# A two-layer message-passing kernel: node norms and node matmuls moved from their own phases into the edge phases

### What does this kernel compute?

```
x = _layernorm(x + _L0_gnn_ref(x, node_vec1, edge_attr_4, edge_attr_8, ..., src, dst), axis=-1)
x = _layernorm(x + _L1_gnn_ref(x, node_vec1, src, dst, edge_attr_4, edge_attr_16, ...), axis=-1)

gs = f_s[edge_src]                         # inside a round: gather by source
mid0 = w0 * gs * y0[:, None]               # w0: edge network
seg = lambda x: jax.ops.segment_sum(x, edge_dst, num_segments=N) * inv
```

### What does the change do?

The node phase between the layers and the phase after layer 1 are taken out. In their place each edge phase handles blocks of 256 nodes (two tiles), one block per four groups, two rounds of four groups behind the loads. Per block: SyncE loads the acc rows (and, in layer 0, base rows that were first spilled to DRAM), VectorE adds and takes moments, ScalarE takes the root and normalizes. In layer 0 TensorE then transposes (4) and multiplies (4), ScalarE evacuates and stores f, VectorE makes the new base; in layer 1 ScalarE stores the output. The last two blocks of a layer follow its last group. Both hidden layers of the edge network share one PSUM bank, which frees a bank for the blocks. GpSimd does no node work between or after the layers. The check that chooses between the fast and the general edge code also tests that a block's acc rows are complete when it is loaded.

```diff
-SPAN_STEPS = 12
+SPAN_STEPS = 15
+PAIR = 2
+BLOCKS = NT // PAIR
+READY = UNROLL + 2
+LATE = 2
...
+TAIL = (Block(BLOCKS - 2, 1, (5, 4, 7)), Block(BLOCKS - 1, 2, (3, 0, 1)))
+def block_at(g, lag, c):
+    if g.c % UNROLL != c:
+        return None
+    if g.j is not None:
+        return Block(g.j - lag)
+    i = g.c // UNROLL - lag
+    return Block(i) if 0 <= i < BLOCKS - 2 else None
+def all_blocks(eng, body):
...
+        def store_base(sp, k):
+            cols = slice(k * CH, (k + 1) * CH)
+            sp.dma_start(base0_v[:, cols, :], base[:, cols, :]).then_inc(nb[0]["base_out"], 16)
+        def load_block(sp, l, blk):
+            n = nb[l]
+            if blk.reused():
+                sp.wait_ge(n["variance"], blk.i)
+                sp.sem_inc(s["tick"], 1)
+            sp.dma_start(mine(rows_in, blk), block_rows(acc_b[l], blk)).then_inc(n[f"in{blk.slot}"], 16)
+            if l == 0:
+                if blk.first():
+                    sp.wait_ge(n["base_out"], 16 * CHUNKS)
+                sp.dma_start(own_in[:, blk.slot], block_rows(base0_b, blk)).then_inc(n[f"in{blk.slot}"], 16)
...
+                if L.deep and g.j is None and g.c == UNROLL:
+                    load_attr_b(sp)
+                    sp.wait_ge(n0["base"], CHUNKS)
+                if L.deep and g.j is None and UNROLL <= g.c < UNROLL + CHUNKS // 2:
+                    store_base(sp, 2 * (g.c - UNROLL))
+                    store_base(sp, 2 * (g.c - UNROLL) + 1)
                 if g.j is not None or g.c >= STORE_LAG:
                     store(g.plus(-STORE_LAG))
-            for c in range(2 * UNROLL):
+                blk = block_at(g, LATE, 3)
...
+            for c in range((LATE + 1) * UNROLL):
                 body(G(None, c))
-            with sp.Fori(2, GROUPS // UNROLL) as j:
...
         def edge_sp_general(sp, L):
             e = es[L.n]
             _, n = turns(L.deep)
+            if L.deep:
...
-            def help_sums(i, b):
-                pool.wait_ge(n2[f"in{b}"], i * 8 + 16)
-                if reused(i):
-                    pool.wait_ge(n2["made"], i + (b - 1))
-                last, k = slice(CH - HELPED, CH), bass.ds((i + b) * CH + (CH - HELPED), HELPED)
-                nc.gpsimd.tensor_tensor(resid[:, b, last, :], rows_in[:, b, last, 0:D],
-                                        attr[:, k].unsqueeze(2).to_broadcast([P, HELPED, D]), ALU.mult).then_inc(n2["helped"], 1)
-                pool.wait_ge(n2["helped"], i * 2 + (2 * b + 1))
-                nc.gpsimd.tensor_tensor(resid[:, b, last, :], resid[:, b, last, :], base[:, k, :],
-                                        ALU.add).then_inc(n2["helped"], 1)
-            chunks(pool, help_sums)
+            for b in range(2):
+                pool.wait_ge(n0[f"out{b}"], 16 * (CHUNKS // 2))
+            choose(pool, edge_pool, edge_pool_general, layers[0])
+            pool.wait_ge(nb[0]["out"], 16 * BLOCKS)
+            choose(pool, edge_pool, edge_pool_general, layers[1])
         def narrow(ps, c):
...
@@ -547,6 +614,50 @@
         def activate(L, out, ps, fan_in):
             return nc.scalar.activation(out, ps[:, :], L.func, scale=fan_in ** -0.5)
+        def block_root(act, l, blk):
+            n = nb[l]
+            act.wait_ge(n["variance"], blk.i + 1)
+            nc.scalar.activation(mine(std, blk), mine(std, blk), ACT.Sqrt).then_inc(n["rooted"], 1)
+        def block_normalize(act, l, blk):
+            n, out, rows = nb[l], mine(xn, blk), mine(resid, blk)
+            if blk.reused():
+                if l == 0:
...
+            for j in range(PAIR):
+                col = PAIR * blk.slot + j
+                last = nc.scalar.activation(out[:, j, :], rows[:, j, :], ACT.Identity,
+                                            bias=shift[:, 0, col:col + 1], scale=rstd[:, 0, col:col + 1])
+            last.then_inc(n["normed"], 1)
+            if l == 1:
+                act.wait_ge(n["normed"], blk.i + 1)
+                act.sem_inc(s["tick"], 1)
+                act.dma_start(block_rows(out_b, blk), out).then_inc(n["out"], 16)
+        def block_turned(act, blk):
+            n, ps = nb[0], bank[blk.banks[0]]
+            act.wait_ge(n["transposed"], blk.i + 1)
+            nc.scalar.activation(turned2(blk)[0:DX, :, :], ps[0:DX, 2 * P:4 * P].rearrange("p (j n) -> p j n", j=PAIR), ACT.Copy)
+            nc.scalar.activation(turned1(blk), ps[:, 0:2 * P].rearrange("p (j n) -> p j n", j=PAIR),
+                                 ACT.Copy).then_inc(n["turned"], 1)
+        def block_scaled(act, blk, j):
+            n, ps, out = nb[0], bank[blk.banks[1 + j]], two[:, 0, blk.slot]
+            if j == 0 and blk.reused():
+                act.wait_ge(n["out"], blk.i * 16)
+            act.wait_ge(n["base"], blk.i * PAIR + (j + 1))
+            nc.scalar.activation(out[:, j, :], ps[:, 0:D], ACT.Copy, scale=attr_b[:, blk.tile(j)]).then_inc(n["made"], 1)
+            if j == PAIR - 1:
+                act.wait_ge(n["made"], blk.i * PAIR + PAIR)
+                act.sem_inc(s["tick"], 1)
+                act.dma_start(block_rows(f1_b, blk), out).then_inc(n["out"], 16)
         def edge_act(act, L):
             e = es[L.n]
...
+                    before = block_at(g, LATE + 1, 0)
+                    if before:
+                        block_turned(act, before)
+                    for j in range(PAIR):
+                        before = block_at(g, LATE + 1, 1 + j)
+                        if before:
+                            block_scaled(act, before, j)
+                blk = block_at(g, LATE, 2)
+                if blk:
+                    block_root(act, L.n, blk)
+                blk = block_at(g, LATE, 3)
+                if blk:
...
                 hidden2(G(None, 0))
-            groups(act, body)
-            last = G(None, GROUPS - 1)
+            groups(act, body, LATE + 2)
+            last, before = G(None, GROUPS - 1), Block(BLOCKS - 3)
             evac(last)
+            if L.deep:
+                block_turned(act, before)
             zrows(last)
+            if L.deep:
+                block_scaled(act, before, 0)
             zsums(last)
+            if L.deep:
+                block_scaled(act, before, 1)
+            for blk in TAIL:
+                block_root(act, L.n, blk)
+            for blk in TAIL:
+                block_normalize(act, L.n, blk)
+            if L.deep:
+                for blk in TAIL:
+                    block_turned(act, blk)
+                for blk in TAIL:
+                    for j in range(PAIR):
+                        block_scaled(act, blk, j)
         def edge_act_general(act, L):
             e = es[L.n]
...
+                return mm(hid_ps[:, :], wh1[:, :], ea_parts[:, b, :])
+            return mm(hid_ps[:, :], wt[L.n][:, W_H1:W_H2], ea[:, b, :])
+        def block_turn(pe, blk):
+            n, ps, rows = nb[0], bank[blk.banks[0]], mine(xn, blk)
+            pe.wait_ge(n["normed"], blk.i + 1)
+            if blk.reused():
+                pe.wait_ge(n["made"], blk.i * PAIR)
+                pe.wait_ge(n["base"], blk.i * PAIR)
+            for j in range(PAIR):
+                nc.tensor.transpose(ps[0:DX, (2 + j) * P:(3 + j) * P], rows[:, j, 0:DX], c_(C_IDENT, P))
+                last = nc.tensor.transpose(ps[:, j * P:(j + 1) * P], rows[:, j, DX:D], c_(C_IDENT, P))
+            last.then_inc(n["transposed"], 1)
+        def block_mm(pe, blk, j):
+            n, ps, w = nb[0], bank[blk.banks[1 + j]][:, 0:2 * D].rearrange("p (a n) -> p a n", a=2), wt[1]
+            if j == 0:
+                pe.wait_ge(n["turned"], blk.i + 1)
+            elif blk.banks[1] == blk.banks[2]:
+                pe.wait_ge(n["made"], blk.i * PAIR + 1)
+                pe.wait_ge(n["base"], blk.i * PAIR + 1)
+            mm(ps[:, :, 0:DX], turned2(blk)[0:DX, j, :], w[0:DX, W_N2:W_N2 + 2 * DX].rearrange("p (a n) -> p a n", a=2))
+            mm(ps[:, :, DX:D], turned1(blk)[:, j, :],
+               w[:, W_N1:W_N2].rearrange("p (a n) -> p a n", a=2)).then_inc(n["psum"], 1)
         def edge_pe(pe, L):
             e = es[L.n]
...
                     if q == PAIRS - 1 and g.has(2):
                         hidden1(g.plus(2))
+                    if L.deep and q == 0:
+                        before = block_at(g, LATE + 1, 0)
+                        if before:
+                            block_turn(pe, before)
+                    if L.deep and q == 1:
+                        for j in range(PAIR):
+                            before = block_at(g, LATE + 1, 1 + j)
+                            if before:
+                                block_mm(pe, before, j)
...
             hidden1(G(None, 1))
             edge_weights(G(None, 0), 0)
-            groups(pe, body)
-            last = G(None, GROUPS - 1)
+            groups(pe, body, LATE + 2 if L.deep else 1)
+            last, before = G(None, GROUPS - 1), Block(BLOCKS - 3)
+            if L.deep:
+                block_turn(pe, before)
             projection(last)
```

(229 more changed lines are left out.)

218 lines of the change are left out of this document (71 added, 147 removed).

### What does the profiler show before the change?

One profiled execution on the slowest core, in us unless ns is written; L12 is line 12 of the kernel. 1 busy time (PEld: TensorE's weight loads), 2 busy tenths in 40 slices (PEclk: granted clock), 3 DMA queues, 4 the chain that ended last, 5 costly groups with the idle time before them and its releaser, 6 DMA issues.

```text
span 4440.1 us, 85829 instructions
## 1 busy us (share of the span) xinstructions
PE 3762.0 (85%) x21014; PEld 2857.0 (64%) x21208; DVE 2714.7 (61%) x9078; ACT 1434.9 (32%) x4373; POOL 3184.9 (72%) x3210
## 2 busy tenths in 40 slices
PE   6689898988888989888788889898888889899980
PEld 3467666766666667666556666676666666666760
DVE  7565565565565556565585666666666666666657
ACT  5233333333333333333272222222222222222224
POOL 3677777777777777777437777777777777777763
PEclk9799999999999999999898999999999999999995
DMA  9433333333333333333243333333333333333334
GB/s 344 117 86 87 86 87 86 88 86 86 88 86 86 87 84 88 86 85 87 73 130 78 82 83 81 83 82 83 83 83 82 82 82 82 83 83 82 82 75 147
DMA packets 412988, 416.03 MB, mean 94 GB/s; under 512 B 176528, under 2 KB 347024, under 8 KB 412944
## 3 DMA queue, kind: packets, MB, share of 16 engines
q0 software_dynamic: 150528, 257.10, 23.7%
q1 hardware_dynamic: 234144, 131.84, 10.7%
q10 hardware_dynamic: 28272, 26.60, 1.8%
HBM read 349.21 MB, written 66.03 MB: 94 GB/s over the span
## 4 chain that ended last, share of the span: by engine, by line
POOL 54%; issue 24%; DMA 9%; DVE 6%; PE 3%; ACT 1%; SPq 1%; POOLq 0%; DVEq 0%; ACTq 0%
POOL gath L431 54%; DMA gath<-f,ints 5%; PE bank L722 3%; DMA ysb<-in_y 2%; DMA xn<-in_ea 1%; DVE prod L944 1%; DVE prod L941 1%; ACT two L652 1%; DVE stats L1120 1%; DVE prod L947 1%; SPq L306 1%; DVE gath L1237 0%; DVE resid L1110 0%; DVE std L1126 0%; DMA weights<-in_w 0%
## 5 line engine op out<-in xcount | busy, mean ns | idle before, releaser
L431 POOL DMA_INDIRECT gath<-f,ints x3136 | 3067.4, 978 | 976.1 <-issue 942.6
L722 PEld LDWEIGHTS bank<-sel,prod 128*128 128x128 f32 x12544 | 1677.7, 199 | 1080.1 <-DVE prod L947 740.4
L722 PE MATMUL bank<-sel,prod 128*128 128x64 f32 x12544 | 1691.2, 280 | 458.3 <-DVE prod L947 437.2
L722 PE MATMUL bank<-weights,h 128*128 128x384 f32 x3136 | 1364.1, 518 | 10.5 <-issue 0.4
L941 DVE TENSOR_TENSOR prod<-bank,gath 128x256 f32<-128x256 f32 x1568 | 661.8, 422 | 600.9 <-PE bank L722 517.6
L928 DVE TENSOR_TENSOR gy<-gath,ysb 128x768 f32<-128x768 f32 x392 | 376.5, 960 | 1010.1 <-DMA gath<-f,ints 1010.1
L722 PEld LDWEIGHTS bank<-weights,h 128*128 128x128 f32 x3136 | 551.3, 198 | 217.8 <-issue 169.7
L944 DVE TENSOR_TENSOR prod<-bank,gath 128x192 f32<-128x192 f32 x1568 | 545.5, 348 | 0.0
L533 ACT ACTIVATE zB<-bank 96x128 f32<-96x128 f32 (+1 forms) x784 | 213.8, 273 | 1000.8 <-PE bank L722 992.1
L548 ACT ACTIVATE h<-bank 128x512 f32<-128x512 f32 x588 | 351.4, 598 | 485.1 <-PE bank L722 465.9
L592 ACT ACTIVATE zsum<-bank 128x161 f32<-128x161 f32 x392 | 120.1, 306 | 997.0 <-PE bank L722 990.4
(11 more groups left out here) (85 smaller groups left out, 2254.6 us busy)
## 6 DMA issues: line engine op xcount, KB each, us to landing
gath<-f,ints POOLq DMA_INDIRECT x3136
acc<-zsum SPq DMA_DIRECT2D x392, 80.5 KB, 2.2
ea_parts<-parts SPq DMA_DIRECT2D x392, 48.0 KB
rows_in<-acc SPq DMA_DIRECT2D x28, 563.5 KB, 3.6
f<-two ACTq DMA_DIRECT2D x28, 560.0 KB, 3.8
ea<-in_ea SPq DMA_DIRECT2D x196, 64.0 KB
parts<-gath SPq DMA_DIRECT2D x14, 672.0 KB, 7.3
rows_in<-in_x SPq DMA_DIRECT2D x14, 560.0 KB, 7.0
```

The costliest lines, as they stand in the source:

```text
L431: nc.gpsimd.indirect_dma_start(g_out, None, f_dram[l][:, :], bass.IndirectOffsetOnAxis(ap=idx, axis=0)).then_inc(done, 16)
L722: return nc.tensor.matmul(out, lhsT, rhs, start=start, stop=stop)
```

### How long did it take before?

| what | value |
|---|---|
| median of 3 runs | 4410.04 us (4397.48 to 4412.91) |
| span of the profiled execution | 4440.1 us |
| TensorE matmul (PE) busy | 3762.0 us, 85% |
| GpSimd (POOL) busy | 3184.9 us, 72% |
| VectorE (DVE) busy | 2714.7 us, 61% |
| ScalarE (ACT) busy | 1434.9 us, 32% |
| chain that ended last | POOL 54%, issue 24%, DMA 9%, DVE 6%, PE 3% |

### Did it help?

Run time went down by 3.7%.

The kernel after takes 4247.01 us (median of 4 runs, 4237.63 to 4252.40), the kernel before 4411.46 us (4 runs, 4397.48 to 4412.91). The ratio is 0.9628, with a 95% interval of 0.9609 to 0.9647: 164 us less.

The account below looks back on a forecast made before the run. The prediction took GpSimd's gathers to bound the edge phases, with TensorE the next limit. From 4410 us it took 186 us and added 20 us, giving 4244 us; it predicted 4245 us, 4200 to 4310 us 8 times in 10.

Parts of the forecast that it names:

- The two stretches: Between the layers and at the end, where no gather runs: shortening both was to remove 106 + 80 = 186 us.
- the other terms, put at 20 us: In the edge phases: stalls between engines, the spill of base and more DMA traffic were to add some 20 us.
- The edge loops are bound by the issue of gathers: Edge phases: GpSimd busy or issuing 766.7 + 226.5 of 1000 us; a group takes eight gathers, 10.4 us.
- The gap between the layers falls from 130 to 24 us, the end from 97 to 17 us: Between layers and at the end: only the last two blocks' handling stays, removing 106 + 80 = 186 us.
- The block work fits in TensorE's idle time: Edge phases: a block adds 3 us of TensorE (layer 0 only) per four groups, against 4.6 us idle.
- Stalls between the engines, the spill of base and the DMA traffic cost 20 us: In the edge phases, beside the gathers: these may cost some 20 us in all.
- The strongest way to a slower kernel: Edge loops: 0.6 us more per group, 235 us over 392 groups, giving 4459 us; slower by over 0.5%: chance 0.05.

### Why was the prediction right?

The forecast was 4245 us, and 4247 us were measured. The main cause is that the node work between the layers and after layer 1 no longer stands by itself: from the last gather of layer 0 to the first of layer 1 the trace has 48.1 us where it had 158.9 us, and from the last gather to the end 37.8 us where it had 124.0 us, 197 us less in sum. The same work inside the edge loops costs some 15 us, which the intervals do not tell from nothing: with it left out there, and the gaps as short, the kernel took 4224.85 us, a ratio to the kernel before of 0.9593 (0.9563 to 0.9623), where the full change has 0.9628 (0.9609 to 0.9647).

That the forecast came within 2 us is in part luck. The two stretches gave 197 us and not 186, and taken from the 4411 us of the kernel before that would be 4214 us; the other terms, put at 20 us, took 33 us. The two errors, 11 and 13 us, nearly cancel.

*The edge loops are bound by the issue of gathers.* Right, and shown by cutting the gathers: with six gathers per group in place of eight the kernel before fell from 4399.83 us to 3744.63 us, and the chain that ended last went from 54% GpSimd to 89% TensorE. (A constant stands for the rows of two tiles in eight there.) The cut takes away the transfers of these gathers with their issue; that it is the issue is read from GpSimd's rows, busy or issuing for 993 of 1000 us in the kernel before and waiting for others for 8 us.

*The gap between the layers falls from 130 to 24 us, the end from 97 to 17 us.* Both were a little better, 21.3 and 11.4 us from the first load after the last store, so 109 + 86 = 195 us were saved instead of 186 us; counted from the last gather it is 197 us.

*The block work fits in TensorE's idle time.* Right in the outcome, and the work was sized about right: a block keeps TensorE busy for 3.3 us, VectorE for 2.9 and ScalarE for 4.5, where 3, 4 and 4 us were forecast. The room was mis-sized. The forecast took TensorE's busy time, 888 us of 1000, and gave it 4.6 us per four groups, that is per block. With six gathers per group the loop of layer 0 of the kernel before ran at 8.7 us per group instead of 2016.8 / 196 = 10.3 us, which is 1.6 us of room per group, 6.4 us per block; the block takes 3.5 us of it. The busy time of matmuls overstated how near TensorE was to its limit. A part of that is its clock: the granted clock was 0.97 in the loop of eight gathers and 1.00 in that of six, and the mean scatter matmul 280 and 271 ns. The Trainium skill, "Perfetto Trace Analysis", section "Identifying the Most-Contended Engine", says that matmul busy time is no good measure of how near a kernel is to the limit, and to use the share of weight loading, beside the matmul work done, instead. These traces agree: weight loads were busy for 676 us of that millisecond, and for 783 us of one where TensorE did set the pace, which leaves 14% of room where the pace had 16% and matmul busy time showed 11%. They do not agree with the reason given there, that pipelined matmuls look smaller in a trace: here the busy time was too long, not too short.

*Stalls between the engines, the spill of base and the DMA traffic cost 20 us.* The size is near: the loops were 26 us longer than in a second trace of the unchanged kernel before, whose span is 4406.0 us. Of stalls the traces show nothing: GpSimd's gathers waited no longer with the block work than without it (399.4 and 399.9 us idle in 1700 us). What grew is the length of the gathers themselves, 975 ns on average against 967 ns, which is 25 us over 3136 of them. Without block work in the loops they took 973 ns, and the loops were still 20 us longer than in that second trace, and 16 us shorter than in the first trace of the same kernel before, where a gather took 978 ns. So executions of the unchanged kernel differ by more than this term. What lengthens gathers in one execution and not in another stays open; the spill of base and the shared PSUM bank were not tried by themselves.

*The strongest way to a slower kernel, a loop of TensorE and VectorE that the block work lengthens past the gathers.* It did not happen, but it was the right rival. With six gathers per group the block work lengthened layer 0 by 170.6 us and layer 1 by 12.2 us, all that the gaps gave (184 us), and the kernels before and after took 3744.63 and 3747.56 us.

### What carries over to other kernels?

A phase that stood alone between two loops could here be put into a loop for almost nothing, because one engine sets the loop's pace and the phase runs on the others. Its price is to be read against the pace that the loop would have without that engine, and a cheap way to learn that pace is a run with less of the limiting work. Here 3.5 us per block were hidden behind eight gathers and fully paid behind six, so whoever makes the gathers cheaper later can take back what this change gave. And a single trace of a kernel was here 29 us over the median, with loops 35 us longer than those of a second trace, while the gaps of the two agreed to 1.3 us: compare medians for the whole, and traces stretch by stretch.

### What did the runs show of the hardware that was not expected?

The gathers have no fixed length. In all four traces with eight gathers per group (two of the kernel before, one of the kernel after, one of it without block work in the loops) they were longer in layer 0 than in layer 1: in stretches inside the loops 981 to 996 ns, against 952 to 960 ns, whether block work ran beside them or not. Over all 3136 gathers the means were 967 to 978 ns, and by that the loops of the four traces differ: 35 us between two executions of the unchanged kernel, 34 us of it in the gathers. No run here shows why.

Every block makes ScalarE change its function tables twice, for the root and back to the activation of the edge network (gelu in layer 0, silu in layer 1), 1283 ns each: 2.6 of the 4.5 us that a block costs it in layer 0. The Trainium skill, "ScalarE: Activation LUTs", section "What ACT_TABLE_LOAD costs", gives about 1283 ns for the load, and this trace agrees. It adds a drain of about 1380 ns for every switch, and for that this trace shows no idle time of such a length: before the 24 loads for the root in the millisecond from 1000 us it is 16.0 us in sum, 0.67 us each, and before the 24 for the gelu 0.4 us in sum. The rule of the Trainium skill, under the same title in the section "Table sets: the hidden batching unit", to batch calls by table set is broken here 47 times in the loop of a layer; ScalarE is busy for 44% of that millisecond, and no wait of the gathers is put down to it.

The granted clock of TensorE was higher where it had less idle time: 0.97 of full speed (its upper level, 2.4 GHz) in the millisecond from 1000 us with 888 us busy, 0.99 with the block work and 916 us busy, and 1.00 in a millisecond of the kernel before with six gathers per group, 993 us busy. The mean scatter matmul was 280, 274 and 271 ns in these stretches. The order is loose between 876 and 897 us busy, where milliseconds of the traces with eight gathers have 0.96 to 0.98.
